# A directional graph layer on one core: in the stretch ahead of the edge loop, edge weights loaded later and turned from the pairs, zeros for the first sums stored later, checks that sum as they compare

## The diff under test

- The load of the edge pairs moves from before the fifth piece of x to before the eighth.
- POOL no longer copies the weights out of the pairs; PE's transposes read every second element of the loaded pairs.
- The store of zeros into the first block of `first_sums` moves from the end of the x loads into the first period of the loop and reads a zeroed slice of `spread_b`; SyncE and DVE (part 2 of the first block) wait for it there.
- Two reductions over a row behind a compare become the compare's own `accum_out`.
- Early groups 0 and 1 are normalised beside pieces 4 and 6 and no longer beside 5 and 7.
- ACT does a small Copy ahead of its first real work.

```diff
--- before.py
+++ after.py
@@ -37,7 +37,7 @@
 ADD_CYCLES = 3
 HAND_PARTS = (0, 43, 86, P)
 LEAD = 5
-EARLY_BESIDE = {5: 0, 7: 1, 8: 2, 9: 3, 10: 4}
+EARLY_BESIDE = {4: 0, 6: 1, 8: 2, 9: 3, 10: 4}
 REL, DST, ABS_W, W_ = 0, 1, 2, 3
 NORM_EPS = 1e-5
 SUM_EPS = 1e-8
@@ -133,7 +133,7 @@
         raw_n = rows_in * P
         raw = sb("raw", [P, 5, rows_in, P])
         raw_i = [raw[:, k].bitcast(I32) for k in (0, 1)]
-        raw_f = [raw[:, k] for k in (2, 3, 4)]
+        raw_f = [raw[:, k] for k in (2, 3)]
         assert rows_in <= 4 * HALVES
         eig_sb = w2[:, 0:rows_in, :]
         thr = sb("thr", [P, all_runs], I32)
@@ -225,6 +225,8 @@
         gen_summed = sem("gen_summed")
         gen_kept = sem("gen_kept")
         gen_stored = sem("gen_stored")
+        zeros_set = sem("zeros_set")
+        zeros_stored = sem("zeros_stored")
         gen_loaded = sem("gen_loaded")
         idx_ready = sem("idx_ready")
         early_gathered = sems("early_gathered", EARLY)
@@ -412,22 +414,20 @@
                 if s == 2:
                     load_edges(dst, raw_i[1], dst_loaded)
                     load_edges_rest(dst, raw_i[1], dst_loaded)
-                if s == 5:
+                if s == 8:
                     load_weights()
                 n, rows = super_of(s)
                 for a, b in in_rows(s):
                     sp.dma_start(xh[a:b, super_chunks(s), :], super_rows(x, s)[a:b]).then_inc(x_loaded[s], 16)
-            sp.wait_ge(acc_zeroed, 1)
-            sp.dma_start(init_dram[0], acc[:, 0, :, 0:NB]).then_inc(gen_stored, 16)
             for s in range(supers + 1):
                 n, rows = super_of(s)
                 sp.wait_ge(h_ready, s + 1)
                 for a, b in in_rows(s):
                     sp.dma_start(super_rows(h_dram, s)[a:b], h_sb[a:b, super_chunks(s), :]).then_inc(h_stored, 16)
             sp.wait_ge(h_stored, h_parts)
-            sp.wait_ge(gen_stored, 16)
 
             with sp.If(fast(sp) == 0):
+                sp.sem_inc(gen_stored, 16)
                 with sp.Fori(0, segs) as m:
                     sp.wait_ge(gen_kept, m + 2)
                     carry_waits(sp)
@@ -466,6 +466,10 @@
                 sp.dma_start(sn[:, b, 0:w], snorm[bass.ds(start, w), :].rearrange("n k -> k n").to_broadcast([P, w])
                              ).then_inc(sn_loaded[b], 16)
 
+            def store_zeros():
+                sp.wait_ge(zeros_set, 1)
+                sp.dma_start(init_dram[0], spread_b[:, 0:1, :].to_broadcast([P, PLANES, NB])).then_inc(zeros_stored, 16)
+
             hand_regs = [sp.alloc_register(f"hand{n}") for n in range(HAND_REGS)]
 
             def hand_load_idx(k, u):
@@ -501,6 +505,8 @@
                 if q == 2:
                     load_rows(k, b)
                     if known(k, 0):
+                        store_zeros()
+                        sp.wait_ge(zeros_stored, 16)
                         sp.wait_ge(passed, RING + GROUPS)
                         load_acc(2, 1, AHEAD)
                     elif not known(k, periods):
@@ -554,10 +560,6 @@
                 if g == 0:
                     pool.wait_ge(dst_loaded, 16 * 3)
                     pool.tensor_copy(raw_f[1], raw_i[1]).then_inc(edges_float, 1)
-                if g == 2:
-                    pool.wait_ge(eig_loaded, 16 * 3)
-                    pool.tensor_copy(raw_f[2], eig_sb[:, :, :].rearrange("p r (e k) -> p r e k", k=2)[:, :, :, 0]
-                                     ).then_inc(edges_float, 1)
             pool.wait_ge(edges_turned, 3 * -(-rows_in // 4))
             pool.memset(early_b[:, :, D], 1.0).then_inc(early_ones, 1)
             for g in range(2 * RING, EARLY):
@@ -620,14 +622,17 @@
             pe.wait_ge(consts, 5)
             fill = 0
             for a in range(3):
-                pe.wait_ge(edges_float, a + 1)
+                if a < 2:
+                    pe.wait_ge(edges_float, a + 1)
+                else:
+                    pe.wait_ge(eig_loaded, 16 * 3)
                 for first in range(0, rows_in, 4):
                     if fill >= 4:
                         pe.wait_ge(edges_copied, fill - 3)
                     for r in range(first, min(first + 4, rows_in)):
                         rows = min(P, slots - r * P)
                         last = pe.transpose(bank[fill % 4][:, (r - first) * P:(r - first) * P + rows],
-                                            raw_f[a][0:rows, r, :], ident[0:rows, 0:rows])
+                                            raw_f[a][0:rows, r, :] if a < 2 else eig_sb[0:rows, r, 0:2 * P:2], ident[0:rows, 0:rows])
                     last.then_inc(edges_turned, 1)
                     fill += 1
                 if a == 1:
@@ -823,6 +828,8 @@
             act.dma_start(b1_row[:, :], b1.rearrange("(a n) -> a n", a=1)).then_inc(small_loaded, 16)
             for v, to in ((b2, b2_t), (gamma, gamma_t), (beta, beta_t)):
                 act.dma_start(to[:, :], v.rearrange("(h p) -> p h", p=P)).then_inc(small_loaded, 16)
+            act.wait_ge(consts, 3)
+            act.activation(small[:, 1:2], eps, ACT.Copy)
             act.wait_ge(consts, 5)
 
             def root(s):
@@ -937,6 +944,7 @@
             chained[0] += 1
             for u in (0, 1):
                 dve.memset(sel[:, u, :, SEL:COLS], 0.0).then_inc(grp_consts, 1)
+            dve.memset(spread_b[:, 0, :], 0.0).then_inc(zeros_set, 1)
 
             def set_consts():
                 dve.wait_ge(consts, 5)
@@ -950,16 +958,14 @@
                                        bank[6][:, 0:all_runs].unsqueeze(2).to_broadcast([P, all_runs, RUN_TILES]), ALU.subtract))
                 link(dve.tensor_single_scalar(mask, rel, 0.0, ALU.is_ge))
                 link(dve.scalar_tensor_tensor(out=mask, in0=rel, scalar=float(WINDOW - 1), in1=mask,
-                                              op0=ALU.is_le, op1=ALU.mult))
-                link(dve.tensor_reduce(count[:, 0:1], mask, AX_X, ALU.add))
+                                              op0=ALU.is_le, op1=ALU.mult, accum_out=count[:, 0:1]))
 
             def cast_votes():
                 link(dve.tensor_copy(base_in, thr[:, :]))
                 link(dve.tensor_tensor(base_rel, bank[6][:, 0:all_runs], base_in, ALU.subtract))
                 link(dve.tensor_single_scalar(base_in, base_rel, 0.0, ALU.is_ge))
                 link(dve.scalar_tensor_tensor(out=base_in, in0=base_rel, scalar=float(W - WINDOW), in1=base_in,
-                                              op0=ALU.is_le, op1=ALU.mult))
-                link(dve.tensor_reduce(count[:, 1:2], base_in, AX_X, ALU.add))
+                                              op0=ALU.is_le, op1=ALU.mult, accum_out=count[:, 1:2]))
                 dve.tensor_tensor(vote, count[:, 0:1], count[:, 1:2], ALU.add).then_inc(voted, 1)
                 dve.tensor_copy(bases[:, :, :].rearrange("p a k -> p (a k)")[:, 0:all_runs], base_rel[0:1, :]
                                 ).then_inc(bases_set, 1)
@@ -1177,6 +1183,8 @@
                 if p == 2:
                     dve.wait_ge(rows_ready, j + 1)
                     dve.wait_ge(b_done, j + 1)
+                    if known(j, 0):
+                        dve.wait_ge(zeros_stored, 16)
                     value(0, deg, inv_deg, j, 2, to[0], w).then_inc(val_ready, 1)
                 if p == 3:
                     value(1, weight_abs, inv_abs, j, 4, to[1], w).then_inc(val_ready, 1)
@@ -1250,7 +1258,6 @@
             stage(1, 1, per_period)
             stage(2, 0, per_period)
             dve.wait_ge(small_loaded, 64)
-            dve.wait_ge(gen_stored, 16)
             select(0, 0)
             edge_loop(dve, group, part, ((0,), (1,), (2, 3), ()))
             finish(periods, 0)
```

## The computation

```python
h = relu(layernorm(x))                                   # 6250 x 256
e = concat([h[src], h[dst]], axis=1) @ W1 + b1
deg = seg(ones);  mean_agg = seg(e) / max(deg, 1)
w = eig[:, 0];    s = seg(abs(w)) + 1e-8;   wn = w / s[dst]
dir_av = seg(e * abs(wn));   dir_dx = abs(seg(e * wn) - h)
out = concat([h, mean_agg, dir_av, dir_dx]) @ W2 + b2    # seg = segment_sum over dst
out = relu(batchnorm(out * snorm_n) * gamma + beta)
return x + h + out
```

## The kernel as it stood

| what | value |
|---|---|
| time, median of 3 | 1102.85 us (1101.29, 1102.85, 1107.23) |
| profiled execution, its own time | 1104.42 us |
| span of its trace | 1102.4 us |
| mean granted clock of TensorE | 0.93 |
| PE busy | 834.7 us (76%) |
| POOL busy | 789.8 us (72%) |
| DVE busy | 654.7 us (59%) |
| ACT busy | 242.7 us (22%) |
| POOL gathers in the loop | 765, 954 ns each, and 226.4 us idle put down to issue |

### Profiler output for the unedited kernel

The page is one execution under the profiler, slowest core; times in us unless marked ns, Lnnn a source line. Parts: engine busy times, 40 slices in busy tenths (PEclk is TensorE's granted clock), DMA queues, the critical chain, the costliest instruction groups (busy, mean ns, idle before and its releaser), DMA issues.

```text
span 1102.4 us, 21251 instructions
## 1 busy us (share of the span) xinstructions
PE 834.7 (76%) x5137; PEld 634.0 (58%) x5137; DVE 654.7 (59%) x1791; ACT 242.7 (22%) x464; POOL 789.8 (72%) x844
## 2 busy tenths in 40 slices
PE   2059977777777877777887887778878778778796
PEld 1027755555655666555666666656656566566575
DVE  6967755655654665655655564555555555555666
ACT  5772111111111111111111111111111111111116
POOL 6767777777777777777777777777777777777710
PEclk9999999999999898998988888998898899899998
DMA  9975544545555555554454455555555555445415
GB/s 315 351 217 163 169 120 138 156 139 147 149 149 150 148 148 148 148 147 146 123 161 129 138 150 141 148 148 148 147 149 148 148 145 146 125 134 152 140 35 232
DMA packets 106446, 171.88 MB, mean 156 GB/s; under 512 B 17726, under 2 KB 75819, under 8 KB 106315
## 3 DMA queue, kind: packets, MB, share of 16 engines
q0 software_dynamic: 39408, 107.66, 34.0%
q1 hardware_dynamic: 66089, 62.76, 18.2%
q10 hardware_dynamic: 818, 0.00, 0.0%
HBM read 156.72 MB, written 13.64 MB: 155 GB/s over the span
## 4 chain that ended last, share of the span: by engine, by line
POOL 36%; issue 23%; PE 18%; DMA 13%; DVE 4%; ACT 4%; SPq 1%; DVEq 1%; POOLq 0%; ACTq 0%
POOL ring L610 36%; DMA ring<-h_rows,idx 12%; PE bank L704 7%; PE bank L728 3%; PE bank L721 3%; ACT y_t L920 2%; PE bank L714 2%; PE bank L759 1%; DMA xh<-in_x 1%; PE bank L715 1%; DVE early_stats L976 1%; ACT y_t L838 1%; PE bank L761 1%; ACT ring L859 1%; DVE acc L1119 0%
## 5 line engine op out<-in xcount | busy, mean ns | idle before, releaser
L610 POOL DMA_INDIRECT ring<-h_rows,idx x765 | 729.7, 954 | 237.6 <-issue 226.4
L704 PE MATMUL bank<-ring,sel 128*64 128x257 f32 x1556 | 235.9, 422 | 210.8 <-DMA ring<-h_rows,idx 181.4
L1119 DVE TENSOR_TENSOR acc<-acc,bank 128x189 f32 x416 | 145.8, 351 | 297.0 <-PE bank L715 176.0
L704 PEld LDWEIGHTS bank<-ring,sel 128*64 128x64 f32 x1556 | 108.3, 144 | 283.6 <-issue 164.5
L887 ACT ACTIVATE grp<-bank 128x257 f32<-128x257 f32 x208 | 80.5, 387 | 775.3 <-PE bank L715 772.7
L728 PE MATMUL bank<-acc,w 128*128 128x182 f32 (+2 forms) x840 | 156.3, 333 | 0.0
L721 PE MATMUL bank<-acc,w 128*128 128x182 f32 (+2 forms) x840 | 152.5, 335 | 1.5 <-DVE acc L1135 1.3
L721 PEld LDWEIGHTS bank<-acc,w 128*128 128x128 f32 x840 | 141.3, 207 | 2.0 <-DVE acc L1135 1.9
L728 PEld LDWEIGHTS bank<-acc,w 128*128 128x128 f32 x840 | 139.5, 205 | 0.1
L714 PE MATMUL bank<-ident,grp 128*128 128x128 f32 x416 | 99.3, 324 | 12.7 <-DVE acc L1119 12.6
L1134 DVE TENSOR_TENSOR bank<-spread_b,bank 128x364 f32<-128x364 f32 (+2 forms) x105 | 56.2, 535 | 83.1 <-PE bank L721 77.9
(11 more groups left out here) (108 smaller groups left out, 621.3 us busy)
## 6 DMA issues: line engine op xcount, KB each, us to landing
acc<-first_sums SPq DMA_DIRECT2D x34, 819.0 KB
ring<-h_rows,idx POOLq DMA_INDIRECT x765
raw<-h_rows SPq DMA_DIRECT2D x640, 1.0 KB
thr<-h_rows SPq DMA_DIRECT2D x640, 1.0 KB
xh<-in_x SPq DMA_DIRECT2D x12, 512.0 KB, 11.5
h_rows<-y_t SPq DMA_DIRECT2D x12, 512.0 KB
h_rows_sb<-h_rows SPq DMA_DIRECT2D x33, 182.0 KB
out<-xh SPq DMA_DIRECT2D x11, 512.0 KB
```

Of the source, the lines that this page charges most:

```text
L610: pool.indirect_dma_start(out=to[:, 0:D], out_offset=None, in_=h_dram, in_offset=bass.IndirectOffsetOnAxis(ap=idx[:, b, q * TILES + t:q * ...
L704: last = pe.matmul(group_ps[q % 2][u * COLS:(u + 1) * COLS, :], sel[:, q % 2, t, :], rows, start=(v == 0), stop=(v == RUN_TILES - 1), tile ...
L1119: dve.tensor_tensor(to, to, turned[:, :, u, 0:SEL].rearrange("p h (v n) -> p v h n", v=SUMS), ALU.add).then_inc(added, 1)
```

## A guess before measuring

The prediction took the chain through DVE, ACT and PE ahead of POOL's nearly always busy loop as the bound; 1.6 + 1.8 + 0.5 us made 3.9 us off, hence 1099.0 us, 8 times in 10 between 1095.5 and 1103.0.

## Timing with the edit

The kernel needs nearly the same time, 0.44% less.

| kernel | median us | runs | ratio to before, 95% interval |
|---|---|---|---|
| before | 1104.14 | 10 | |
| after | 1098.86 (1097.82 to 1103.52) | 10 | 0.9956 [0.9945, 0.9967] |

The change takes 4.9 us by the ratio (0.0044 x 1104.14), 5.3 us by the medians. The span of the profiled execution went from 1102.4 to 1097.2 us.

A forecast was written before the change was run, and what follows sets the result against it.

The forecast's parts named there:

- the chain: Ahead of the loop: DVE, then ACT, then PE's first groups, which release POOL's first gather into spare rows; 3.9 us off.
- the earlier piece: DVE ahead of the loop: the fifth piece of x no longer waits behind the pairs; 0.5 us taken.
- POOL's sum: POOL ahead of the loop: loses the copy, 1.00 us, and starts its early gathers about 1.2 us sooner.
- The two reductions: DVE ahead of the loop: both reductions come off the chain, 1.02 + 0.59 = 1.6 us.
- The early group: DVE ahead of the loop: statistics of early group 0 move into the idle 4.81 us; 1.8 us.
- The room at POOL: Up to the first gather into spare rows: copy, sooner start and 2.60 us of waiting let POOL follow by some 4.7 us.
- the gate: At POOL's first gather into spare rows: PE's first groups still decide when it starts, at 83.22 us before the change.
- The store of zeros costs nothing: Store moved into the loop's first period: over 10 us pass before anything reads it, so no cost.

## Looking back

### Why the prediction was right in its time and wrong in its sum

The prediction said 1099.0 us, a gain of 3.9 us; measured were 1098.86 us, and 4.9 us by the ratio of 0.9956. The direction held, and so did two links of the chain: PE releases POOL's first gather into spare rows, and from there the loop hands the head start on to its last gather. That the time came out within 0.2 us is luck. The 3.9 us were taken from 1102.85 us, the median of three runs; ten runs gave 1104.14, and from there the same sum would have said 1100.2. The stretch ahead of the loop gained 7.0 us, not 3.9, and in the profiled execution 1.6 us of it were lost again on PE near the end.

**The main cause.** The 830 KB of edge pairs stood ahead of the fifth piece of x, and DVE idled 4.81 us until that piece landed at 22.98 us. With the pairs behind the seventh piece, and one early group's statistics in the gap, DVE starts piece 5 at 20.21 us with the early group already done. These two edits alone, in the kernel before, moved the last gather from 1052.06 to 1047.50 us, 4.56 us of the 6.84 that the whole change moves it, and made the time 0.9960 [0.9946, 0.9974] of before. On DVE that was 1.50 us of the wait for piece 5, 1.73 us of the early group, and 1.10 us of a compare that no longer met a copy on POOL (see below). With only the load put back to its old place the changed kernel waited 2.72 us for piece 5 again, its last gather came 3.95 us later, and it took 1101.36 us.

**The step that failed: the earlier piece.** The prediction gave 0.5 us for an earlier fifth piece, on the guess that the gathered rows of early group 0 would be there only at 20 to 21 us and would hold DVE up. They were there by 18.47 us. Piece 5, too, was earlier than its term said: with the early groups alone put back in the changed kernel DVE took it at 18.64 us without a wait, 4.3 us sooner than in the kernel before. The term was 2.77 us (22.98 to 20.21), over five times the 0.5. The 20 to 21 us fit a kernel without the small Copy on ACT: in the kernel before, the fourth gather of that group started at 14.29 us, and the median from issue to landing was 6.1 us. With the Copy in, it started at 12.69. With the Copy alone taken out of the changed kernel the rows came at 19.79 us, and the last gather 1.21 us later. The prediction counted the Copy for POOL's sake only, but it pays through DVE.

**The term that was missing: POOL's copy slowed DVE.** The compare over the records took 1.71 us before and 0.59 us after, with nothing changed in it. In the kernel before, POOL's copy of the weights ran across it. With an idle copy of the same shape added to the changed kernel so as to meet it, the compare took 1.54 us and all that follows came 0.8 us later. The prediction took the copy off POOL's sum only. Taking it away was not the only way to this gain: in the kernel before with only the new order of loads and early groups, the copy waited for the pairs until 26.13 us, behind the compare, which took 0.61 us. The row was there to be read: 1.71 us for a one-input compare whose neighbour with two inputs of the same size took 1.03. The Trainium skill, page "SBUF — State Buffer", section "Who interferes with whom", has a VectorE operation in a two-port mode and a GpSimd instruction exclude each other for a whole instruction, and counts tensor_scalar among those that can. The trace agrees on the size (0.95 us added by a copy of 0.94), though DVE's row starts 0.15 us ahead of the copy's.

**The terms that held.** The two reductions: 1.6 us said; the compare with its reduction went from 2.12 to 1.07 us (27.56 to 29.68 before, 23.80 to 24.87 after) and the second pair from 1.25 to 0.64, together 1.66, the sum being read out in 0.08 us. The early group: 1.8 us said, 1.73 us. With 2.77 for the piece and 1.12 for the compare that makes 7.3 us, of which 0.6 us went to operations in between that got a little longer; DVE reached piece 8 6.71 us earlier and ACT its last group 6.97 us earlier.

**The room at POOL was larger than said.** The prediction let POOL follow by 4.7 us (1.00 for the copy, 1.2 for the sooner start, 2.60 of waiting; they add up to 4.8). POOL's first gather into spare rows moved by 6.78 us. The 2.98 us put down to issue ahead of the loop's first gather were left out of that sum, but they were mostly a wait for h's store, which ACT sets: with ACT 7 us earlier they shrank to 0.16 us. Where POOL was ready sooner than the store, its first gather started 0.80 us behind the first load that SyncE issues after the same wait (65.14 and 65.93 us in the kernel before, 61.35 and 62.15 with the zeros stored early again). Ahead of the first gather into spare rows POOL still waited 1.46 us for PE, so PE did remain the gate.

**"The store of zeros costs nothing" holds at the end and not on the way.** The late store overlapped DVE's load of window bases into registers, which took 3.02 us for 1.42 with the store early. With the store alone put back the adds behind that load came 1.53 us earlier, but POOL's loop started 1.88 us later, and the last gather was 0.01 us away. That kernel took 1097.27 us, 0.9936 [0.9914, 0.9958]; whether it is faster than the changed kernel (0.9956 [0.9945, 0.9967]) these intervals don't say.

**Where the gain shrank.** From the first gather into spare rows to the last gather the head start stayed between 6.3 and 7.2 us, as the prediction had it. In the last groups the end hangs on PE and on the clock that it is granted: in the profiled execution of the changed kernel one group of 8 matmuls took 1.80 us for 1.09, with a granted clock of 0.57 in those 4 us for 1.00, and from the start of the last gather to the end it took 52.0 us for 50.3. With the Copy taken out of the changed kernel that stretch was 52.0 us as well, with 0.57 in the same place, and in the five other variants, four of which hold most of the change, 50.3 to 50.4 us. Each was profiled once, so whether the change itself puts the lower clock there more often is open. The times hint that it was not this one execution alone: over ten runs the gain was 4.9 us, 3.6 to 6.1 by the interval, and the head start of 6.84 us lies above it.

### What to carry to other kernels

In a loop that one engine fills with back-to-back work, the stretch ahead is worth its full length, and it is governed by what the first waiting engine waits for: put behind it in the DMA queue whatever is needed later, and put work whose inputs are already there into the gap. Compare each row on the critical chain with a neighbour of the same size, since a long one (1.71 us beside 1.03) tells of an engine next door, and taking that work away, or moving it out of the way, then pays on both engines. Judge a head start by where the last turn of the loop lands (6.84 us here) besides the end of the span (5.2 us), as a lower clock near the end hid 1.6 us here.

### What the runs showed of the hardware

- A one-input DVE compare of 128 x 832 float32 took 0.59 to 0.61 us alone and 1.54 and 1.71 us across a POOL copy of 0.94 and 1.00 us. A DVE reduction of the same 128 x 832 took its 1.02 us also across such a copy (0.98 us, in the kernel before with the new order alone).
- In the kernel before with the new order alone, even a small DVE operation (128 x 4, two inputs in SBUF), 0.13 us elsewhere, took 1.54 us beside a POOL cast: it started at 14.32 us and ended within 0.02 us of the cast's end at 15.84. In two other kernels the same operation started while a cast ran and ended 0.02 and 0.03 us behind it, after 0.23 and 0.53 us. That it was held up by the cast was not tried by itself.
- A load of six registers from SBUF on DVE's queue took 0.81 us at its fastest; in the place where it took 1.41 to 1.42 us in the three kernels that stored the zeros early it took 2.93 to 3.81 us in the five kernels that stored 819 KB of zeros at that time.
- An `accum_out` on a compare of 128 x 832 cost one instruction of 0.08 us behind it, and the compare itself kept its 1.02 us.
